# A GNN's second product in three fp32r products, its rows partly on GpSimd, and a reordered start

### What is the reference?

```python
x = x + _L0_gnn_ref(_layernorm(x), adj, L0_gnn_weight, L0_gnn_bias)
x = x + _L0_ffn_ref(_layernorm(x), L0_ffn_weight)
x = x + _L1_gnn_ref(_layernorm(x), adj, L1_gnn_Wq, L1_gnn_Wk, L1_gnn_Wv)
x = x + _L1_ffn_ref(_layernorm(x), L1_ffn_W, L1_ffn_b)

def _L0_gnn_ref(x, adj, weight, bias):
    y = jnp.einsum('nm,bmd->bnd', adj, x)
    out = jnp.einsum('bnd,do->bno', y, weight) + bias
    return out
```

### What does the change do?

The GNN weight and y are each split in two fp32r parts (the rounded value, and what rounding lost); gnn_part sums three products of the parts in place of one fp32 product. ScalarE makes y's high part with its copy, VectorE the low part (low_y). From unit 3 on GpSimd writes the first norm's rows, and for every unit but the last it writes half of the second norm's. Means are made on ScalarE, and y is copied behind the squares there. Norms run four units ahead. At the start unit 0 is loaded and normalised in halves, units 2 and 3 of x are loaded ahead of the attention's and the MLP's weights, and ScalarE takes its first root before it issues its loads.

```diff
-        y_t = [b[:].rearrange("p (b e n) -> p b e n", b=UB, e=DT) for b in (buf_m, buf_t)]
+        y_t = [[b[part][:].rearrange("p e b n -> p (e b n)").rearrange("p (b e n) -> p b e n", b=UB, e=DT) for part in (0, 1)]
+               for b in (xn_t, qk_t)]
+        gnn_parts = [v_sb[part][:, 0].rearrange("p e d -> p (e d)").rearrange("p (e d) -> p e d", e=DT) for part in (0, 1)]
...
-            for par in range(2):
-                sp.dma_start(unit(x_all, par), unit(x_rows, par)).then_inc(x_loaded[par], 16)
+            for b, loaded in ((0, half_loaded), (1, x_loaded[0])):
+                sp.dma_start(half(x_all, 0, b), half(x_rows, 0, b)).then_inc(loaded, 16)
+            sp.dma_start(unit(x_all, 1), unit(x_rows, 1)).then_inc(x_loaded[1], 16)
+            sp.dma_start(ffn_w_sb[:], rows_of(ffn_w)).then_inc(ffn_loaded, 16)
             sp.dma_start(wv_raw.rearrange("p (e d) -> p e d", e=DT), rows_of(wv_turned)).then_inc(wv_loaded, 16)
-            sp.dma_start(ffn_w_sb[:], rows_of(ffn_w)).then_inc(ffn_loaded, 16)
+
+            def load_pair(j):
+                for par in range(2):
+
+                    sp.wait_ge(x_loaded[par], 16 * j)
+                    stand_alone(sp, "sp")
+                    sp.dma_start(unit(x_all, 2 * j + par), unit(x_rows, 2 * j + par)).then_inc(x_loaded[par], 16)
+
+            load_pair(1)
             for dst, src in ((wq_sb, wq), (wk_sb, wk), (adj_nat[:], adj)):
                 sp.dma_start(dst, rows_of(src)).then_inc(att_loaded, 16)
             sp.dma_start(mlp_sb[:], mlp).then_inc(mlp_loaded, 16)
...
+            with sp.Fori(2, UNITS // 2) as j:
+                load_pair(j)
...
+            def first_rows(k):
+                pool.wait_ge(ln_rstd[0], k + 1)
+                pool.wait_ge(y_done, UB * (k - 1))
+                for i in range(UT):
+                    ins = pool.tensor_scalar(xn_a[k % 2][:, i, :], x_all[:, UT * k + i, :], centre[:, i:i + 1],
+                                             rstd[:, 0, i:i + 1], ALU.add, ALU.mult)
+                ins.then_inc(ln_rows[0], 1)
+
+            def last_rows(k):
+                pool.wait_ge(ln_rstd[1], k + 1)
+                for i in range(NT, UT):
+                    ins = pool.tensor_scalar(xn_all[:, UT * k + i, :], x_all[:, UT * k + i, :], nmean_a[k % 2][:, i:i + 1],
+                                             rstd[:, 1, i:i + 1], ALU.add, ALU.mult)
+                ins.then_inc(ln_rows[1], 1)
+
             def add_bias(k):
                 pool.wait_ge(ln_rows[0], k + 1)
-                pool.tensor_tensor(unit(x_all, k), unit(x_all, k),
-                                   bias_bc.unsqueeze(1).to_broadcast([P, UT, D]), ALU.add).then_inc(bias_added, 1)
-
-            add_bias(0)
-
-            with pool.Fori(1, UNITS) as k:
+                for b in range(UB):
+                    ins = pool.tensor_tensor(half(x_all, k, b), half(x_all, k, b),
+                                             bias_bc.unsqueeze(1).to_broadcast([P, NT, D]), ALU.add)
+                ins.then_inc(bias_added, 1)
+
+            for k in range(3):
                 add_bias(k)
+            first_rows(3)
+            add_bias(3)
+            for k in range(UNITS - 1):
+                last_rows(k)
+                if k + 4 < UNITS:
+                    first_rows(k + 4)
+                    add_bias(k + 4)
...
+            act.wait_ge(consts_ready, 1)
+            act.activation(most[:], eps[:], ACT.Sqrt)
...
             def root(n, k, src=None):
 
                 act.wait_ge(ln_moments[n], k + 1)
+                if n == 0:
+                    if after(k, 1):
+                        act.wait_ge(ln_rows[0], k)
+                    act.activation(centre, mv[:, :, 0], ACT.Copy, scale=-1.0)
                 act.activation(std[:, n], mv[:, :, 1], ACT.Sqrt, bias=eps[:, 0:1]).then_inc(ln_std[n], 1)
 
-            def spread(n, k):
-
+            def spread(n, k, par=0):
+
+                mean_of = nmean_a[par] if n == 1 else nmean
+                if n == 1:
+                    act.wait_ge(x1_added, UB * (k + 1))
+                    act.activation(mean_of[:], sums[:], ACT.Copy, scale=-1.0 / D).then_inc(ln_moments[n], 1)
...
                     ins = act.activation(xn_all[:, UT * k + i, :], x_all[:, UT * k + i, :], ACT.Square,
-                                         bias=nmean[:, i:i + 1], accum_out=squares[:, i:i + 1])
+                                         bias=mean_of[:, i:i + 1], accum_out=squares[:, i:i + 1])
                 ins.then_inc(ln_squares[n], 1)
                 act.wait_ge(ln_squares[n], k + 1)
                 act.activation(std[:, n], squares[:], ACT.Sqrt, scale=1.0 / D, bias=eps[:, 0:1]).then_inc(ln_std[n], 1)
...
 
                 act.wait_ge(ln_shift[n], k + 1)
                 stand_alone(act, "act")
-                for i in range(UT):
+                for i in range(NT if n == 1 else UT):
                     ins = act.activation(xn_all[:, UT * k + i, :], x_all[:, UT * k + i, :], ACT.Identity,
                                          scale=rstd[:, n, i:i + 1], bias=shift[:, n, i:i + 1])
                 ins.then_inc(ln_rows[n], 1)
...
-            act.wait_ge(consts_ready, 1)
-            root(0, 0)
+            def root_half(n, b, moments_of, nth, std_of):
+                act.wait_ge(moments_of, nth)
+                act.activation(std[:, n, b * NT:(b + 1) * NT], mv[:, b * NT:(b + 1) * NT, 1], ACT.Sqrt,
+                               bias=eps[:, 0:1]).then_inc(std_of, 1)
+
+            root_half(0, 0, half_step, 2, half_std)
+            root_half(0, 1, ln_moments[0], 1, ln_std[0])
 
             def move_y(k, par, b):
                 act.wait_ge(y_done, UB * k + b + 1)
-                act.copy(y_t[par][:, b].rearrange("p e n -> p (e n)"), psum[:, Y[b], :]).then_inc(y_moved, 1)
+                act.copy(y_t[par][0][:, b].rearrange("p e n -> p (e n)"), psum[:, Y[b], :]).then_inc(y_moved, 1)
 
             def phase_a(k, par, final=None):
 
                 nxt2 = final is None or final + 2 < UNITS
-                nxt3 = final is None or final + 3 < UNITS
+                nxt4 = final is None or final + 4 < UNITS
                 if final == UNITS - 1:
                     root(1, k)
                     return
+                spread(1, k, par)
                 if nxt2:
-                    move_y(k + 2, par, 0)
-                spread(1, k)
-                if nxt3:
-                    root(0, k + 3)
-                if nxt2:
-                    move_y(k + 2, par, 1)
+                    for b in range(UB):
+                        move_y(k + 2, par, b)
+                if nxt4:
+                    root(0, k + 4)
                 scale_rows(1, k)
 
-            root(0, 1)
+            def spread_weight_amax():
+
+                act.wait_ge(amax_parts, 1)
+                act.wait_ge(consts_ready, 2)
+                act.activation(diagonal[:, 1], ident[:], ACT.Copy, scale=amax_p[:, 1:2]).then_inc(amax_spread, 1)
+
+            act.wait_ge(gnn_loaded, 32)
+            act.copy(gnn_parts[0].rearrange("p e d -> p (e d)"),
+                     gnn_w_sb[:].rearrange("p e d -> p (e d)")).then_inc(weights_high, 1)
             for b in range(UB):
                 move_y(0, 0, b)
+            root(0, 1)
             root(0, 2)
+            spread_weight_amax()
             for b in range(UB):
                 move_y(1, 1, b)
+            root(0, 3)
             act.wait_ge(wv_loaded, 16)
             act.copy(wv_t[0][:].rearrange("p e d -> p (e d)"), wv_raw).then_inc(weights_high, 1)
             phase_a(0, 0)
-            with act.Fori(0, UNITS // 2 - 2) as j:
+            with act.Fori(0, UNITS // 2 - 3) as j:
                 phase_a(2 * j + 1, 1)
                 phase_a(2 * j + 2, 0)
-            for k in range(UNITS - 3, UNITS):
+            for k in range(UNITS - 5, UNITS):
...
-            pe.wait_ge(ident_ready, 1)
-            idle_turns(PREP, 22)
+            pe.wait_ge(ident_ready, 3)
+            idle_turns(PREP, 13)
             pe.wait_ge(adj_loaded, 16)
-            pe.wait_ge(gnn_loaded, 32)
 
 
             def y_part(k, par):
-                pe.wait_ge(ln_rows[0], k + 1)
                 for b in range(UB):
+                    if not after(k, 1) and b == 0:
+                        pe.wait_ge(half_step, 4)
+                    else:
+                        pe.wait_ge(ln_rows[0], k + 1)
                     if after(k, 1):
-                        pe.wait_ge(y_moved, UB * (k - 1) + b + 1)
+                        pe.wait_ge(y_low, UB * (k - 1) + b + 1)
                     for e in range(DT):
                         for m in range(NT):
                             mm = pe.matmul(psum[:, Y[b], e * N:(e + 1) * N],
...
 
             def gnn_part(k, par):
                 for b in range(UB):
-                    pe.wait_ge(y_moved, UB * k + b + 1)
+                    pe.wait_ge(y_low, UB * k + b + 1)
                     if after(k, 1):
```

(169 more changed lines are left out.)

11 lines of the change are left out of this document (4 added, 7 removed).

### What does the profiler show before the change?

How to read it: one execution, slowest core, us unless ns; L and a number is a source line. 1 busy time by engine, 2 the same in 40 slices (tenths; PEclk the granted TensorE clock), 3 DMA queues, 4 the chain that set the end, 5 groups by cost and what they waited for, 6 DMA issues and landing times.

```text
span 458.4 us, 9589 instructions
## 1 busy us (share of the span) xinstructions
PE 417.7 (91%) x2760; PEld 366.7 (80%) x2760; DVE 390.7 (85%) x1108; ACT 320.8 (70%) x788; POOL 264.5 (58%) x267
## 2 busy tenths in 40 slices
PE   6999999999976889999999999999999999488990
PEld 6887878787865788999999999999999989375540
DVE  3889999999898787999999999999999889885740
ACT  1267778787853466889888988889888987435840
POOL 2442332424201565999999999999999544715105
PEclk9999999999999999999999999999999999969996
DMA  8787000000000000011101110111001111101000
GB/s 253 276 238 219 34 0 0 0 0 0 1 1 0 1 0 3 1 46 46 46 0 46 46 46 3 43 46 46 33 13 46 46 47 46 47 1 51 4 1 12
DMA packets 19493, 20.47 MB, mean 45 GB/s; under 512 B 856, under 2 KB 19344, under 8 KB 19344
## 3 DMA queue, kind: packets, MB, share of 16 engines
q1 hardware_dynamic: 18400, 19.38, 12.8%
q10 hardware_dynamic: 688, 0.66, 0.6%
q0 software_dynamic: 384, 0.19, 0.3%
HBM read 11.74 MB, written 8.49 MB: 44 GB/s over the span
## 4 chain that ended last, share of the span: by engine, by line
PE 55%; DVE 23%; issue 8%; POOL 5%; ACT 4%; DMA 4%; DVEq 2%; ACTq 0%; SPq 0%; POOLq 0%
PE psum L978 9%; PE psum L954 9%; PE psum L944 9%; PE psum L965 8%; DVE stats L1181 5%; DMA x_all<-in_x 4%; DVE amax_u L1304 3%; DVE x_all L1296 3%; PE psum L907 3%; PE psum L926 3%; PE psum L988 2%; PE psum L825 2%; PE psum L1069 2%; POOL q_rows L454 2%; DVE buf_n L1205 1%
## 5 line engine op out<-in xcount | busy, mean ns | idle before, releaser
L421 POOL TENSOR_TENSOR x_all<-x_all,q_rows 128x1024 f32 (+1 forms) x16 | 38.0, 2372 | 80.5 <-DVE buf_n L1205 43.8
L476 POOL TENSOR_TENSOR rel_low<-buf_r,rel_high 128x256 fp32r<-128x256 f32 x64 | 59.4, 949 | 28.7 <-ACT rel_high L662 27.9
L558 ACT ACTIVATE xn_all<-x_all,nmean (+1 forms) x120 | 59.6, 498 | 5.2 <-ACT nmean L641 2.8
L569 ACT ACTIVATE xn_all<-x_all,shift,rstd (+1 forms) x120 | 62.2, 592 | 1.4 <-DVE shift L1223 1.1
L462 POOL TENSOR_TENSOR x_all<-x_all,xn_all (+1 forms) x32 | 45.9, 1456 | 14.3 <-DVE v_high L1715 12.2
L1181 DVE BATCH_NORM_STATS2 stats<-x_all 128x6 f32 (+1 forms) x132 | 46.0, 408 | 7.2 <-DMA x_all<-in_x 6.8
L454 POOL TENSOR_TENSOR q_rows<-buf_t,buf_m 128x512 bf16<-128x512 f32 x30 | 39.9, 1349 | 8.3 <-DVE buf_t L1376 8.3
L840 PE MATMUL psum<-adj_t,buf_n 128*128 128x256 f32 x128 | 29.7, 385 | 3.5 <-DVE buf_n L1205 3.5
L654 ACT CAST qk_t_high<-psum 128x512 fp32r<-128x512 f32 x32 | 18.5, 578 | 20.6 <-PE psum L944 20.6
L634 ACT ACTIVATE buf_n<-x_all,shift,rstd 128x256 f32 (+1 forms) x60 | 32.7, 594 | 0.0
L840 PE MATMUL psum<-adj_t,buf_w 128*128 128x256 f32 x128 | 29.7, 386 | 1.7 <-DVE buf_w L1205 1.5
(11 more groups left out here) (227 smaller groups left out, 1265.4 us busy)
## 6 DMA issues: line engine op xcount, KB each, us to landing
x_all<-in_x SPq DMA_DIRECT2D x16, 512.0 KB, 4.4
out<-x_all SPq DMA_DIRECT2D x16, 512.0 KB, 2.9
mlp_sb<-in_mlp SPq DMA_DIRECT2D x1, 1255.5 KB, 12.2
adj_t<-in_adj_turned ACTq DMA_DIRECT2D x1, 256.0 KB, 4.5
gnn_w_sb<-in_gnn_w ACTq DMA_DIRECT2D x1, 256.0 KB, 6.4
q_t<-in_wv_turned SPq DMA_DIRECT2D x1, 256.0 KB, 9.0
ffn_w_sb<-in_ffn_w SPq DMA_DIRECT2D x1, 256.0 KB, 9.2
buf_r<-in_wq SPq DMA_DIRECT2D x1, 256.0 KB, 8.0
```

Source lines behind the costliest of these rows:

```text
L476: ins = pool.tensor_tensor(rel_t[1][:, b, m], rel_32[:, b, m], rel_t[0][:, b, m].bitcast(F32), ALU.subtract)
L558: ins = act.activation(xn_all[:, UT * k + i, :], x_all[:, UT * k + i, :], ACT.Square, bias=nmean[:, i:i + 1], accum_out=squares[:, i:i + 1])
L569: ins = act.activation(xn_all[:, UT * k + i, :], x_all[:, UT * k + i, :], ACT.Identity, scale=rstd[:, n, i:i + 1], bias=shift[:, n, i:i + 1])
```

### What were the times without the change?

| | |
|---|---|
| time, median of 3 runs | 459.76 us (459.5 to 460.12) |
| profiled execution | 460.23 us, span 458.4 us, mean granted TensorE clock 0.977 |
| busy over the span | TensorE 417.7 us, VectorE 390.7, ScalarE 320.8, GpSimd 264.5 |
| busy between 45 and 60 us | TensorE 14.52 of 15 us, VectorE 14.46, ScalarE 11.57, GpSimd 4.89 |
| DMA between 0 and 21 us | busy 80%, 269 GB/s |
| issue to landing, median | x unit 4.4 us, turned adjacency 4.5, GNN weight 6.4, MLP weights 12.2 |

### What did the forecast say?

TensorE and VectorE were taken as nearly full in the first stage, with a new ScalarE loop then holding each unit at 6.85 us; -6.2 + 2.4 + 2.9 = -0.9 us gave 458.9 us, range 453.5 to 463.5.

### Faster or slower?

| | before | after |
|---|---|---|
| time, median (four runs each) | 459.73 us (459.5 to 460.12) | 463.45 us (462.52 to 463.79) |
| profiled execution | 460.23 us, span 458.4 | 462.52 us, span 460.8 |

The account below looks back on a forecast made before the run.

Parts of the forecast that it names:

- TensorE and VectorE both get shorter: First stage's units, 7.36 us each before: TensorE's work falls to about 6.6 us a unit, VectorE's also to about 6.6.
- A loop over ScalarE holds the unit at 6.85 us: First stage: ScalarE moves y only after the squares; twelve units take 82.2 us instead of 88.35, 6.2 saved.
- The forecast's terms: First-stage unit: mean/start 0.5, squares/root 2.3, two copies of 0.575, low part 0.69, inversions 0.6, four adds at 0.35 pitch.
- The first add at 25.3 us: Start of first stage: low parts, weight's low part and unit 3's norm precede unit 0's add; 2.4 us lost.
- Units 12 to 15 at 21.9 us: End of first stage: FFN weight's steps no longer hide in VectorE's wait; 21.9 instead of 19.0 us, 2.9 lost.
- the terms: First stage as a whole: -6.2 + 2.4 + 2.9 = -0.9 us.
- Nothing behind it changes: Stages after the first, attention layer included: no change in time, so the total is 458.9 us.
- The strongest way to slower: First stage: ScalarE's loop at 7.1 us and first add at 26.5 instead of 25.3 give 463 us; slower overall 0.36.

### Why the change is slower, and where the prediction failed

The main cause: the change's own gain of about 2 us in the first stage is real, but the attention layer, which the change doesn't edit, gives it back and 2 us more: there, in the profiled execution, seven of ten units take 0.60 us longer each (4.2 us), because VectorE's exponent step (0.68 us before) takes up to 1.85 us in them, standing behind the second half of GpSimd's row add. With that add cut in four parts and nothing else altered, the changed kernel took 458.37 us, 2.0 us less than the kernel before; the same cut in the kernel before gave 460.19, no change.

Point by point:

- **TensorE and VectorE both get shorter: right.** Between 45 and 60 us VectorE is busy 13.01 of 15 us instead of 14.46 while the units run faster. A row of the windows after (sum, then PE, PEld, DVE, ACT, POOL busy, granted clock, DMA share, GB/s):

```profile
45.00:60.00 15.00, 14.56 (x88) 13.04 (x88) 13.01 (x49) 10.32 (x36) 12.24 (x18) 1.00 0.05 18
```

- **A loop over ScalarE holds the unit at 6.85 us: right, and close.** Between 45 and 60 us the chain of waits after runs as forecast, from the last add over the mean, the squares, y's high and low parts and the inversions to the next adds; before, it stayed on VectorE. The unit is 6.72 us; twelve took 80.68, forecast 82.2, before 88.35. The forecast's terms add up to 6.64 us, and overlaps can only lower a sum, so the 6.85 did not follow from them; that it came close is in part luck.
- **The first add at 25.3 us: too early.** It came at 26.26, 3.31 us later than before instead of 2.4. In the last 5 us ahead of it VectorE waits for ScalarE's high parts (0.94 and 0.33 us) and for a root (0.46). The granted TensorE clock between 21 and 30 us, 0.81 after and 1.00 before, is not the reason: with GpSimd's add in the attention layer cut in four parts, which leaves the start as it is, the clock stayed at 1.00 there, and the first add still came at 25.99, with x's first half in place 0.35 us earlier.
- **Units 12 to 15 at 21.9 us: too long.** They took 20.98. The first stage as a whole gained 2.37 us, where the terms gave 0.9.
- **"Nothing behind it changes": the step that failed.** The forecast put the later stages' change at nothing; in the profiled execution the attention layer came to 4.2 us more. The engines' programs behind the first stage are the same, but their timing is not. VectorE's attention loop now lies elsewhere in its instruction stream, and its turn takes 0.47 us instead of 0.40. Moving the loop of the kernel before to instructions 442 to 506, by semaphore increments ahead of VectorE's first work and nothing else, made the same 0.47 and held five of ten steps: 462.24 us. Moving the changed kernel's loop to 512 to 576 in the same way brought back 0.40, and no step was held in its trace; the time, 461.26 us, did not fall as far: the 64 increments delay the first stage by 2.07 us, and the other 0.8 us above 458.37 are not explained. Laying a tile that the change adds elsewhere in memory left the gap at 0.47 to 0.52.
- **Why 0.07 us become 0.60 a unit.** VectorE's exponent step meets the border between the two halves of GpSimd's row add, whose second half starts 1.24 to 1.26 us after the first. In the kernel before the step starts at 1.14 to 1.17 and goes first. In the changed kernel it starts at 1.22 to 1.28, and in seven of ten turns the second half goes first. The step then lasts 1.1 to 1.2 us longer, and 0.60 us of that reach the unit, over the add of the MLP behind it and the release of the next products.
- **The strongest way to slower** was named as a loop over ScalarE at 7.1 us and a late first add. Its 463 us is nearly the measured time, but by another way: that loop ran at 6.72.

The Trainium skill, "SBUF — State Buffer", section "SBUF: two separate sides", says that VectorE, in an instruction of a two-port mode or with two inputs in SBUF, and GpSimd share a pair of ports as an exclusive lock, which whichever starts first keeps for a whole instruction while the other fully blocks. The trace agrees: 1.85 us against 0.68 for the step when GpSimd's half was first, 3.00 against 2.53 for the add when the step was. No run here shows by which of the two conditions the exponent step would take that lock. The Trainium skill, "Runtime: NRT & Kernel Launch", section "Instruction fetch mechanics", says that instructions are fetched in blocks of 256, that crossing a block's boundary is mostly hidden, and that a branch out of the current two blocks stalls. The runs show a boundary between instructions 471 and 506, which holds no multiple of 256 as compiled instructions are counted here (512 lies just behind it), and 0.07 us for each turn of a loop across it (0.10 us from the branch itself to the next instruction). That it is the page's boundary is not shown.

The traces hold a second such place. The branch of the first stage's loop takes 0.19 us in the changed kernel, and 0.29 with 17, 23 or 64 increments ahead; the twelve units there then took 81.99, 81.12 and 81.20 us instead of 80.68. Four late turns of 0.10 us each make 0.4 of that; the other 0.9 us with 17 increments are not explained. From VectorE's 296 records between the two loops' branches, and from which increments make which loop late, the two places lie some 240 to 330 instructions apart, an estimate.

What stays open: the law of these boundaries; how many steps are held in the executions without a profile; and about 0.5 us of the gain, lost in the profiled execution between the first stage's last unit (2.37 us ahead) and the first sum of squares (1.85). On the held steps: the profiled run, at 462.52 us, is the fastest of the four, and two kernels with all ten held took 464.44 and 465.08, but these had 23 and 17 increments ahead and a slower first stage. On the 0.5 us: with GpSimd's add in four parts, where the code up to there is the same, nothing was lost (2.64 and 2.66 us ahead), so it belongs to the execution and not to the change.

### What carries over to other kernels?

An edit to one stage can shift, by tens of nanoseconds, which of two engines goes first in a later one; where a VectorE step and a long GpSimd instruction meet in each turn of a loop, look for the step's longest duration and not only its median, before and after. Cutting GpSimd's instruction into shorter ones bounds what such a meeting can cost (1.85 us became 0.75 here), and it cost the kernel without held steps nothing (460.19 against 460.18 us). And code that isn't edited can still change its time, when code ahead of it in the same engine's stream gets longer or shorter.

### What did the runs show of the hardware?

- A loop's turn on VectorE took 0.40 or 0.47 us for the same instructions, by where the loop lay in its stream (five loops across instructions 471 to 506: late; 401 to 465 and 512 to 576: not).
- The outcome of the meeting is nearly all or nothing where the add is in two halves: a start of the step up to 1.19 us after the add's gave 0.68 to 0.70 us, one from 1.25 us on 1.79 to 1.84. In between, at 1.22 to 1.24 us, identical turns of one loop came out either way (0.68 or 1.86), with the step's and the second half's starts within 0.04 us of each other.
- Sixty-four semaphore increments took 0.093 us each and kept VectorE until about 7.1 us, where its first work had started at 3.84. Instructions that do no work, and that no busy time shows, held the first add back by 1.57 us.
- A branch back on VectorE took 0.19 to 0.20 us to the next instruction, or 0.29 to 0.31 (from the second turn on), by where the loop lay in the stream: in the attention's loop 0.29 to 0.31 across instructions 471 to 506, in the first stage's 0.29 with 17, 23 or 64 increments ahead.
